# A block shared by two experts: 36 blocks in a mixture-of-experts stage where there were 39

## The chip, the cores and the metric

The kernel runs on one NeuronCore of a Trainium2 chip, written directly against the engines: TensorE (matrix products), VectorE, ScalarE, GpSimd and SyncE (SP) each have their own instruction stream, and semaphores order them. The metric is the device time of one execution in microseconds. The kernel before takes 1159.98 us, the median of 3 runs (1157.55 to 1160.27).

## The reference, cut to what matters

Two images of 256 channels and 32 x 32 pixels go through two layers. Each layer is a convolution part with a residual, then a mixture of experts over the 2048 pixels ("tokens"). The change touches the mixtures alone. In each:

```python
logits = norm(tok) @ gate_w              # [2048, 8]
pick the two best of E = 8 experts for each token, with softmax weights w1, w2
h = act(x @ w1[e] (+ b1[e]))             # 256 -> 1024; ReLU in the first layer, GELU in the second
y = h @ w2[e] (+ b2[e])                  # 1024 -> 256
tok = residual + w1 * y_first + w2 * y_second
```

All of it is float32.

## The kernel before, in words

2048 tokens with two experts each are 4096 rows. `moe(m)` (m = 0 and 1 for the two layers) has a piece on every engine. VectorE routes: it counts the tokens of each expert, gives each expert whole blocks of P = 128 rows, and computes for each row its block and its place in it. The worst case is `SLOT_BLOCKS = TOPK*NTOK//P + E - 1 = 39` blocks, and 39 are always run. TensorE turns the one-hot tables into index lists (L1469): `idx_g` (which token to gather for each slot), `idx_s` (where to scatter), and VectorE makes `btab` (the expert of each block, L1183).

Then the blocks run as a pipeline:

- **GpSimd** (`moe`, L487): gathers the 128 rows of block b from DRAM (`th_d`) into one of two buffers `xd` by an indirect DMA (L501), and scatters the results from `yb` to `y_d` (L505). In a loop, so each time it first copies the block's index column to a fixed place (L498, L524, L533).
- **SP** (`copy_w1`, L369): copies the first matrix of the block's expert, 1 MB, from the `arena`, where all experts lie, into one of two buffers `w1cur` (L373), as soon as the block two before has used its buffer. Before the first block it waits for the experts (L366) and for the routing (L367).
- **TensorE** (L1461 to L1519): `block_in` transposes the gathered rows (L1476), `up` multiplies by the first matrix into PSUM as 8 x 2 products of 128 x 128 x 128 with the weights stationary, so that the hidden layer has its features on the partitions (L1485), and `down` makes 8 products with the hidden layer stationary and 256 columns of the second matrix moving, straight from the arena at an address in a register (L1496). The order in a step is `up(b)`, `block_in(b+1)`, `down(b-1)`.
- **ScalarE** (L743 to L775): copies the transposed rows out of PSUM (L745, or L748 in the second layer), then makes the hidden layer: one ReLU of 1024 columns (L757), or 8 GELUs of 128 columns, each with its own bias column (L760).
- **VectorE** (`result`, L1196): copies the 256 result columns from PSUM to `yb` (L1203), or adds `b2` (L1205), once the scatter before has ended.

Each engine runs these as a loop of two blocks a turn, with some blocks outside (on TensorE three of 39). Behind the stage SP waits for all scatters and loads `y_d` back for the weighted sum (L390, L1220).

Other lines that are used below: L1434 is transposes in the first layer's convolution; L1546 a projection in the second layer, whose first and last parts have 64 stationary columns, two products for the two halves of the PSUM partitions in turn; L1577 a convolution with 32 stationary columns and four such quarters; L988 a product on VectorE that reads 1024 columns of PSUM; L706 an 8-column copy on ScalarE.

## Time and profile before

| | us |
|---|---|
| runs | 1157.55 to 1160.27, median 1159.98 |
| the profiled execution's own time | 1158.73 |
| its span, first to last instruction | 1156.7 |
| TensorE busy in the span | 970.2 (84%) |
| VectorE, ScalarE, GpSimd busy | 467.1, 319.4, 338.8 |
| granted TensorE clock, mean | 0.903 of full speed |

The span is what the profile shows; the execution's own time has some 2 us around it. All sums are made against this one execution. An engine that is busy is not for that reason the one that sets the time: that is read from the chain of waits that ended last, and from what stands in each stretch.

### The profile page before, as it was taken

Reading aid. Unit: us, or ns where it says so; the run is one execution under the profiler, and the core shown is the slowest. Engines: PE = TensorE matmul, PEld = TensorE weight load, DVE = VectorE, ACT = ScalarE, POOL = GpSimd, SP = SyncE. Lnnn points to the kernel's source line nnn. Section 1 sums busy time; section 2 is a strip of 40 time slices with the busy share of each in tenths; the row PEclk is TensorE's granted clock in tenths of the full one; section 3 lists DMA queues with packets and bytes.
Section 4 is the critical chain, followed back from the end, with each engine's and each line's share of the span. In section 5 each row is a group of like instructions: output and inputs, shape, how many; then the busy total and the mean of one; then the engine's idle time right before and its main releaser. Section 6 shows DMA issues by size and latency. Waiting matters only on the chain.

```text
span 1156.7 us, 18402 instructions
## 1 busy us (share of the span) xinstructions
PE 970.2 (84%) x6290; PEld 799.9 (69%) x6291; DVE 467.1 (40%) x775; ACT 319.4 (28%) x787; POOL 338.8 (29%) x427
## 2 busy tenths in 40 slices
PE   7988558999369999999994597995199999999992
PEld 5665447777259999999993332234199999999982
DVE  2934799996820000000003599978600000000004
ACT  2344112211311111111111541004344444444421
POOL 5290059930013333333323220000123333333320
PEclk8977778999769999999997699998599999999995
DMA  3049910003975555555544099858845555555526
GB/s 141 0 65 137 138 17 1 1 1 142 417 306 182 181 181 181 180 181 181 181 144 159 1 289 188 180 146 356 343 157 180 180 182 179 181 181 181 181 82 222
DMA packets 38434, 188.73 MB, mean 163 GB/s; under 512 B 6676, under 2 KB 10132, under 8 KB 25364
## 3 DMA queue, kind: packets, MB, share of 16 engines
q1 hardware_dynamic: 27100, 149.77, 39.4%
q0 software_dynamic: 8368, 30.70, 8.9%
q10 hardware_dynamic: 2928, 7.76, 2.3%
q8 instruction: 23, 0.38, 0.1%
q14 instruction: 15, 0.12, 0.0%
HBM read 72.32 MB, written 20.95 MB: 81 GB/s over the span
## 4 chain that ended last, share of the span: by engine, by line
PE 71%; DVE 15%; DMA 8%; issue 3%; ACT 2%; SPq 1%; ACTq 0%; DVEq 0%; POOL 0%; POOLq 0%
PE PS L1485 25%; PE PS L1496 23%; DVE tokens L988 7%; PE PS L1577 6%; DMA arena<-in_ex 4%; PE PS L1434 2%; PE PS L1417 2%; DVE tokens L1220 2%; PE PS L1346 2%; PE PS L1339 2%; PE PS L1476 1%; PE PS L1369 1%; PE PS L1546 1%; PE PS L1382 1%; DMA arena<-y_d 1%
## 5 line engine op out<-in xcount | busy, mean ns | idle before, releaser
L1485 PEld LDWEIGHTS PS<-blocks,tokens 128*128 128x128 f32 x2496 | 295.0, 194 | 9.4 <-issue 4.2
L1485 PE MATMUL PS<-blocks,tokens 128*128 128x128 f32 x2496 | 296.0, 278 | 4.3 <-ACT blocks L748 1.9
L1496 PE MATMUL PS<-arena,blocks 128*128 x1248 | 282.5, 379 | 1.8 <-DVE blocks L1205 0.9
L1496 PEld LDWEIGHTS PS<-arena,blocks 128*128 128x128 f32 x1248 | 231.0, 190 | 30.7 <-issue 2.6
L1434 PE MATMUL PS<-ctab,tokens 128*128 128x128 f32 x800 | 108.1, 286 | 31.8 <-DVE tokens L988 29.1
L1205 DVE TENSOR_TENSOR blocks<-PS,tokens 128x256 f32<-128x256 f32 x39 | 16.6, 424 | 279.1 <-PE PS L1496 279.1
L1203 DVE COPY blocks<-PS 128x256 f32<-128x256 f32 x39 | 16.6, 425 | 276.2 <-PE PS L1496 276.2
L1434 PEld LDWEIGHTS PS<-ctab,tokens 128*128 128x128 f32 x800 | 90.5, 145 | 49.5 <-DVE tokens L988 49.4
L988 DVE TENSOR_TENSOR tokens<-arena,PS 128x1024 f32<-128x1024 f32 x100 | 113.4, 1207 | 0.6 <-ACT PS L665 0.6
L505 POOL DMA_INDIRECT y_d<-blocks,cur_s x78 | 78.1, 1002 | 61.2 <-POOL cur_s L524 59.6
L501 POOL DMA_INDIRECT blocks<-th_d,cur_g x78 | 77.0, 987 | 61.2 <-POOL cur_g L498 57.4
L760 ACT ACTIVATE blocks<-PS,b_sb 128x128 f32<-128x128 f32 x312 | 84.9, 383 | 4.3 <-PE PS L1485 4.2
L745 ACT ACTIVATE blocks<-PS 128x256 f32<-128x256 f32 x39 | 15.0, 384 | 249.0 <-PE PS L1476 249.0
L524 POOL COPY cur_s<-idx_s 128x1 int32 x72 | 13.1, 182 | 239.3 <-DVE blocks L1203 120.6
L748 ACT ACTIVATE blocks<-PS,ln_gb 128x128 f32<-128x128 f32 x78 | 31.5, 454 | 180.7 <-PE PS L1476 180.7
L1262 DVE SCALAR_TENSOR_TENSOR arena<-arena,shared 128x870 f32<-128x870 f32 (+8 forms) x48 | 64.6, 1347 | 1.7
L491 POOL DMA_DIRECT2D th_d<-tokens x2 | 1.3, 628 | 197.6 <-ACT tokens L729 135.9
L1577 PE MATMUL PS<-arena,tokens 128*32 128x512 f32 (+1 forms) x448 | 47.6, 583 | 8.2 <-issue 8.2
L1458 PE MATMUL PS<-ctab,tokens 128*128 128x128 f32 x64 | 15.4, 425 | 44.2 <-ACT tokens L699 21.4
L1458 PEld LDWEIGHTS PS<-ctab,tokens 128*128 128x128 f32 x64 | 12.7, 224 | 46.7 <-ACT tokens L699 28.2
L1577 PEld LDWEIGHTS PS<-arena,tokens 128*32 128x32 f32 x448 | 16.0, 114 | 39.9 <-issue 37.5
L757 ACT ACTIVATE blocks<-PS 128x1024 f32<-128x1024 f32 x39 | 39.7, 1017 | 5.7 <-PE PS L1485 5.7
(243 smaller groups left out, 1021.2 us busy)
## 6 DMA issues: line engine op xcount, KB each, us to landing
tokens<-arena SPq DMA_DIRECT2D x78, 1024.0 KB, 4.8
arena<-in_ex SPq DMA_DIRECT2D x16, 2048.0 KB, 21.9
arena<-cpad_d SPq DMA_DIRECT2D x40, 304.0 KB, 10.6
arena<-y_d SPq DMA_DIRECT2D x16, 512.0 KB, 7.7
cpad_d<-arena ACTq DMA_DIRECT2D x6, 722.0 KB, 8.8
th_d<-tokens POOLq DMA_DIRECT2D x2, 2048.0 KB, 14.9
arena<-tokens ACTq DMA_DIRECT2D x20, 128.0 KB, 6.7
arena<-arena POOLq DMA_DIRECT2D x4, 600.0 KB, 20.4
```

The costliest lines, as they stand in the source:

```text
L501: nc.gpsimd.indirect_dma_start(out=xd[buf], out_offset=None, in_=th_d[m][:, :], in_offset=bass.IndirectOffsetOnAxis(ap=cur_g[:, buf:buf + ...
L505: nc.gpsimd.indirect_dma_start(out=y_d[m][:, :], out_offset=bass.IndirectOffsetOnAxis(ap=cur_s[:, 0:1], axis=0), in_=yb, in_offset=None).t ...
L748: ins = nc.scalar.activation(xT[:, k], PS[:, 0, k * P:(k + 1) * P], ACT.Identity, bias=ln_gb[:, KC + k:KC + k + 1], scale=ln_gb[:, k:k + 1])
L757: ins = nc.scalar.activation(hT[buf].rearrange("p j n -> p (j n)"), h, ACT.Relu)
L760: ins = nc.scalar.activation(hT[buf][:, j], h[:, j * P:(j + 1) * P], ACT.Gelu, bias=b1_sb[:, bass.ds(e * KH + j, 1)])
L988: V.tensor_tensor(prodA[n % 4].rearrange("p (a c) -> p a c", c=CG), xi[dx][:, qt * QT + dy:qt * QT + dy + QT, :].rearrange("p t (g c) -> p ...
L1262: V.scalar_tensor_tensor(o, iv[:, y0 + ky - 3:y1 + ky - 3, x0 + kx - 3:x1_ + kx - 3], w, o, ALU.mult, ALU.add).then_inc(s_cv, 1)
L1434: ins = T.matmul(PS[:, RING + k, j * P:(j + 1) * P], prodA[n % 4][:, j * C + k * P:j * C + (k + 1) * P], ident, is_transpose=True, start=( ...
L1458: ins = T.transpose(PS[:, i % 4, j * P:(j + 1) * P], src3[:, t, k * P:(k + 1) * P], ident)
L1485: ins = T.matmul(PS[:, 1 + 2 * buf + j // 4, (j % 4) * P:(j % 4 + 1) * P], w1cur[buf][:, k * HID + j * P:k * HID + (j + 1) * P], xT[:, k], ...
L1496: ins = T.matmul(PS[:, 5, 0:C], hT[buf][:, j], arena[:, bass.ds(e * EW + (KC * HID + j * C), C)], start=(j == 0), stop=(j == KH - 1))
L1577: ins = T.matmul(PS[g * 32:(g + 1) * 32, n % 2, 0:pairs * W].rearrange("p (y x) -> p y x", y=pairs), diag[o][4 * b + g][:, kx], stack[i % ...
```

## The change

There are now 31 whole blocks and 5 shared ones, 36 in all. Routing counts for each expert the whole blocks, and a rest of at most 64 rows becomes a half block; two half blocks of any two experts make one shared block. In the order of execution a shared block stands behind every six whole ones (positions 6, 13, 20, 27 and 34). All loops over blocks are written out, so index columns have fixed addresses and GpSimd's copies of them are gone.

A shared block runs like this. `up_rows` multiplies with the rows stationary, 64 for each expert, and 512 columns of the first matrix moving: the first expert's from the arena, the second's from `w1cur`; the two go to the lower and the upper half of the PSUM partitions. VectorE copies the 1024 hidden columns out of PSUM (`rows_out`), eight transposes (`turn_rows`) bring the features to the partitions, and from there ScalarE goes on as before, in the second layer with 16 GELUs of 64 columns. `down` again makes two products for each j, 64 stationary columns each: the first expert's second matrix from the arena, the other's from a new buffer `w2cur`, which SP fills with one more 1 MB copy. TensorE's order around a shared block p: `down(p-2)`, `up_rows(p)`, `block_in(p+1)`, `down(p-1)`, `turn_rows(p)`, `up(p+1)`, `block_in(p+2)`, `down(p)`.

```diff
-SLOT_BLOCKS = TOPK * NTOK // P + E - 1
+BIGS, PAIRED = TOPK * NTOK // P - 1, 5
+SLOT_BLOCKS = BIGS + PAIRED
+BIG_RUN = 6
+ORDER = tuple(b for i in range(PAIRED) for b in (*range(i * BIG_RUN, (i + 1) * BIG_RUN), BIGS + i)) + tuple(range(PAIRED * BIG_RUN, BIGS))
...
+        w2cur = [th[:, 0:KH * C], shared[:, 0:KH * C]]
+        hrow = th[:, E * C:E * C + HID]
...
+                def copies_for(p):
+                    i = entries_of(p)[-1]
+                    e = sp.value_load(btab[0:1, i:i + 1], min_val=0, max_val=E - 1)
+                    if p >= 2 and is_pair(p - 2):
+                        sp.wait_ge(s_rows, m * PAIRED + ORDER[p - 2] - BIGS + 1)
+                    elif p >= 2:
+                        sp.wait_ge(M[m]["h_ps"], p - 1)
+                    sp.dma_start(w1cur[p % 2], arena[:, bass.ds(e * EW, W1N)]).then_inc(M[m][f"w1cur{p % 2}"], 16)
+                    if p and is_pair(p - 1):
+                        i = entries_of(p - 1)[-1]
+                        e = sp.value_load(btab[0:1, i:i + 1], min_val=0, max_val=E - 1)
+                        if ORDER[p - 1] > BIGS:
+                            sp.wait_ge(M[m]["y_ps"], ORDER.index(ORDER[p - 1] - 1) + 1)
+                        else:
+                            sp.wait_ge(M[m]["stored"], 16)
+                        sp.dma_start(w2cur[m], arena[:, bass.ds(e * EW + W1N, KH * C)]).then_inc(s_w2, 16)
...
-                link(gather(0, 0))
-                gather_rows(0)
+                gather(0)
                 pool.wait_ge(s["routed"], 2)
...
+                gather(1)
+                for p in range(SLOT_BLOCKS):
+                    if p + 2 < SLOT_BLOCKS:
+                        pool.wait_ge(s["xT_ps"], p + 1)
+                        gather(p + 2)
+                    if p:
+                        pool.wait_ge(s["y"], p + 1)
+                        scatter(p - 1)
...
+                        n = P // len(experts_)
                         for j in range(KH):
-                            ins = nc.scalar.activation(hT[buf][:, j], h[:, j * P:(j + 1) * P], ACT.Gelu, bias=b1_sb[:, bass.ds(e * KH + j, 1)])
+                            for i, e in enumerate(experts_):
+                                ins = nc.scalar.activation(hT[buf][:, j, i * n:(i + 1) * n], h[:, j * P + i * n:j * P + (i + 1) * n], ACT.Gelu,
+                                                           bias=b1_sb[:, bass.ds(e * KH + j, 1)])
...
+                link(V.tensor_tensor(by_kind(prev2), cnt.unsqueeze(1).broadcast_to([P, 2, E]),
+                                     const("less").unsqueeze(2).broadcast_to([P, 2, E]), ALU.subtract))
+                c3 = rcmp[:, 0:2 * E * NT].rearrange("p (e j) -> p e j", e=2 * E)
+                link(V.tensor_tensor(c3, prev2.unsqueeze(2).broadcast_to([P, 2 * E, NT]),
+                                     const("steps").unsqueeze(1).broadcast_to([P, 2 * E, NT]), ALU.is_gt))
+                link(V.tensor_reduce(n2, c3, AX.X, ALU.add))
...
+                def rows_out(k):
+                    dve.wait_ge(s_rows, m * PAIRED + k + 1)
+                    V.tensor_copy(hrow, PS[:, 6:8, :].rearrange("p a b -> p (a b)")).then_inc(s_rowso, 1)
...
+                for p in range(SLOT_BLOCKS):
+                    if is_pair(p):
+                        rows_out(ORDER[p] - BIGS)
+                    if p:
+                        result(p - 1)
...
+                def up_rows(p, expert):
+
+                    pe.wait_ge(s["xT"], p + 1)
+                    pe.wait_ge(s[f"w1cur{p % 2}"], p // 2 * 16 + 16)
+                    for hf in range(2):
+                        for k in range(KC):
+                            T.matmul(PS[0:HALF, 6 + hf, :], xT[:, k, 0:HALF], arena[:, bass.ds(expert * EW + (k * HID + hf * CK), CK)],
+                                     start=(k == 0), stop=(k == KC - 1))
+                            ins = T.matmul(PS[HALF:, 6 + hf, :], xT[:, k, HALF:], w1cur[p % 2][:, k * HID + hf * CK:k * HID + (hf + 1) * CK],
+                                           start=(k == 0), stop=(k == KC - 1))
+                    ins.then_inc(s_rows, 1)
+
+                def turn_rows(p):
+                    pe.wait_ge(s_rowso, m * PAIRED + ORDER[p] - BIGS + 1)
+                    h = hidden_ps(p)
                     for j in range(KH):
+                        ins = T.transpose(h[:, j * P:(j + 1) * P], hrow[:, j * P:(j + 1) * P], ident)
+                    ins.then_inc(s["h_ps"], 1)
+
+                def down(p, expert):
+                    pe.wait_ge(s["hT"], p + 1)
+                    pe.wait_ge(s["y"], p + 1)
+                    n = P
+                    if is_pair(p):
+                        n = HALF
+                        pe.wait_ge(s_w2, (m * PAIRED + ORDER[p] - BIGS + 1) * 16)
+                    for j in range(KH):
+                        ins = T.matmul(PS[0:n, 5, 0:C], hT[p % 2][:, j, 0:n], arena[:, bass.ds(expert * EW + (KC * HID + j * C), C)],
                                        start=(j == 0), stop=(j == KH - 1))
+                        if is_pair(p):
+                            ins = T.matmul(PS[n:, 5, 0:C], hT[p % 2][:, j, n:], w2cur[m][:, j * C:(j + 1) * C],
+                                           start=(j == 0), stop=(j == KH - 1))
                     ins.then_inc(s["y_ps"], 1)
...
+                for p in range(SLOT_BLOCKS):
+                    if is_pair(p):
+                        up_rows(p, expert_of(p))
+                    else:
+                        up(p)
+                    if p:
+                        last = expert_of(p - 1)
+                    if p + 1 < SLOT_BLOCKS:
+                        pe.wait_ge(s[f"xd{(p + 1) % 2}"], (p + 1) // 2 * 16 + 16)
+                        block_in((p + 1) % 2)
+                    if p:
+                        down(p - 1, last)
+                    if is_pair(p):
+                        turn_rows(p)
```

The routing between L1129 and L1193 is rewritten in the same manner as the three instructions shown: counts, prefix sums and comparisons are made for whole blocks and half blocks together (16 columns where there were 8, 256 where there were 128), a row behind its expert's whole blocks is moved to the half block by a 128-column compare, multiply and add, the row's block comes from a rounded division (three 32-column instructions) where it was a 480-column comparison and sum, and the table of the blocks' experts has 41 entries and four more small instructions. In the second layer VectorE's `result` of a shared block is two additions on 64 partitions each.

## Rows read from the trace of the kernel before

**Rows 1.** The page, the chain that ended last: shares of the span by line.
```profile
PE PS L1485 25%; PE PS L1496 23%; DVE tokens L988 7%; PE PS L1577 6%; DMA arena<-in_ex 4%; PE PS L1434 2%; PE PS L1417 2%; DVE tokens L1220 2%; PE PS L1346 2%; PE PS L1339 2%; PE PS L1476 1%; PE PS L1369 1%; PE PS L1546 1%; PE PS L1382 1%; DMA arena<-y_d 1%
```

**Rows 2.** The chain in order of time, first stage: start us, us, what.
```profile
353.09 3.57 PE PS L1485 x32
356.66 0.22 PE PS L1476 x2
356.88 3.46 PE PS L1496 x16
```

**Rows 3.** A stretch of the first stage: length, busy PE, PEld, DVE, ACT, POOL; PEclk, DMA, GB/s.
```profile
345.85:606.67 260.82, 260.82 (x1802) 245.95 (x1802) 15.29 (x36) 46.74 (x72) 84.24 (x142) 1.00 0.50 177
```

**Rows 4.** Groups by line and form: count, busy us, mean ns, idle before.
```profile
L1485 PE MATMUL PS<-blocks,tokens 128*128 128x128 f32 x2496 | 296.0, 278 | 4.3 <-ACT blocks L748 1.9 <-DMA tokens<-arena 1.8 <-ACT blocks L745 0.6
L1496 PE MATMUL PS<-arena,blocks 128*128 x1248 | 282.5, 379 | 1.8 <-DVE blocks L1205 0.9 <-DVE blocks L1203 0.8
```

**Rows 5.** TensorE's instructions in order of time at L1546.
```profile
657.36 28.04 PE L1546 MATMUL PS<-tokens,shared 128*64 128x512 f32 x80 [0.78 <-ACT tokens L795]
```

**Rows 6.** Groups by form of L1546: 128 and 64 stationary columns, weight loads.
```profile
L1546 PE MATMUL PS<-tokens,shared 128*128 128x512 f32 x48 | 20.9, 594 | 0.0
L1546 PEld LDWEIGHTS PS<-tokens,shared 128*128 128x128 f32 x48 | 9.0, 190 | 11.8 <-issue 10.4 <-ACT arena L814 1.4
L1546 PE MATMUL PS<-tokens,shared 128*64 128x512 f32 x32 | 7.3, 598 | 0.8 <-ACT tokens L795 0.8
```

**Rows 7.** The chain in order of time: 48 transposes of L1434, 112 quarter passes of L1577.
```profile
248.58 5.58 PE PS L1434 x48
...
771.15 6.33 PE PS L1577 x112
```

**Rows 8.** ScalarE in order of time: one ReLU, four 8-column copies, eight GELUs.
```profile
293.13 0.52 ACT L706 ACTIVATE blocks<-PS 128x8 f32<-128x8 f32 x4
...
349.95 1.02 ACT L757 ACTIVATE blocks<-PS 128x1024 f32<-128x1024 f32 x1
...
894.38 2.18 ACT L760 ACTIVATE blocks<-PS,b_sb 128x128 f32<-128x128 f32 x8
```

**Rows 9.** The group of VectorE's 1024-column instructions that read PSUM.
```profile
L988 DVE TENSOR_TENSOR tokens<-arena,PS 128x1024 f32<-128x1024 f32 x100 | 113.4, 1207 | 0.6 <-ACT PS L665 0.6
```

**Rows 10.** DMA issues: count, KB each, median us from issue to landing.
```profile
tokens<-arena SPq DMA_DIRECT2D x78, 1024.0 KB, 4.8
...
y_d<-blocks,cur_s POOLq DMA_INDIRECT x78, 2.5
```

**Rows 11.** VectorE in order of time, routing of the second stage.
```profile
813.76 0.29 DVE L1142 TENSOR_TENSOR shared<-blocks,ctab 128x128 f32<-128x128 f32 x1
...
815.51 0.42 DVE L1155 TENSOR_TENSOR blocks<-blocks 128x256 f32<-128x256 f32 x1
...
819.16 1.46 DVE L1167 TENSOR_TENSOR shared<-ctab,blocks 128x1248 bf16<-128x1248 f32 x1
```

**Rows 12.** The chain in order of time: head and tail of the second stage.
```profile
830.50 0.19 POOL cur_g L498
...
830.96 5.47 DMA blocks<-th_d,cur_g
...
1126.78 0.18 POOL cur_s L533
```

**Rows 13.** The chain in order of time: head of the first stage.
```profile
282.36 43.88 DMA arena<-in_ex
...
326.95 5.08 DMA tokens<-arena
```

**Rows 14.** VectorE in order of time, end of the first stage's routing.
```profile
325.27 0.18 DVE L1190 TENSOR_SCALAR idx_g<-blocks 128x39 int32<-128x39 f32 x1
```

**Rows 15.** The page, busy time and instruction count of each engine.
```profile
PE 970.2 (84%) x6290; PEld 799.9 (69%) x6291; DVE 467.1 (40%) x775; ACT 319.4 (28%) x787; POOL 338.8 (29%) x427
```

**Rows 16.** The page, the queue with TensorE's instructions: packets, MB, share of 16 engines.
```profile
q8 instruction: 23, 0.38, 0.1%
```

More of the change, by code:

```diff
@@ L78 @@
 NEG = -1.0e30
+ROUNDER = float(3 * 2 ** 22)
 CONST_PARTS = [("ident", P), ("mean", P), ("before", P), ("ones", P), ("iota_p", P), ("iota_b", SLOT_BLOCKS),
-               ("iota_e", E), ("eye_c", CC), ("lt_e", E * E), ("steps", NT), ("tok_hi", TOPK * NT), ("tok_lo", TOPK * NT), ("dump1", 1), ("eps6", 1), ("eps5", 1), ("eps55", 1)]
+               ("gran", GRANULES), ("from_end", 2 * PAIRED), ("less", 2), ("iota_e", E), ("eye_c", CC), ("lt_e", E * E), ("steps", NT), ("tok_hi", TOPK * NT), ("tok_lo", TOPK * NT), ("dump1", 1), ("eps6", 1), ("eps5", 1), ("eps55", 1)]
 def offsets(parts):
@@ L367, in expert_weights @@
                 sp.wait_ge(M[m]["routed"], 1)
-                def copy_w1(b, buf):
-                    e = sp.value_load(btab[0:1, bass.ds(b, 1)], min_val=0, max_val=E - 1)
-                    if not (isinstance(b, int) and b < 2):
-                        sp.wait_ge(M[m]["h_ps"], b - 1)
-                    sp.dma_start(w1cur[buf], arena[:, bass.ds(e * EW, W1N)]).then_inc(M[m][f"w1cur{buf}"], 16)
-                for b in range(2):
-                    copy_w1(b, b)
+                def copies_for(p):
[14 more added lines that the diff above has]
+                        sp.dma_start(w2cur[m], arena[:, bass.ds(e * EW + W1N, KH * C)]).then_inc(s_w2, 16)
+                for p in range(2):
+                    copies_for(p)
                 if m == 0:
@@ L380, in expert_weights @@
                     sp.dma_start(shared[:, WC_N:WC_N + C], row_c.partition_broadcast(P)).then_inc(s_wc, 16)
-                with sp.Fori(1, (SLOT_BLOCKS - 1) // 2) as i:
-                    copy_w1(2 * i, 0)
-                    copy_w1(2 * i + 1, 1)
-                copy_w1(SLOT_BLOCKS - 1, 0)
+                for p in range(2, SLOT_BLOCKS):
+                    copies_for(p)
                 sp.wait_ge(M[m]["y_stored"], 16 * SLOT_BLOCKS)
@@ L506, in scatter_rows, with scatter @@
+                def scatter(p):
+                    nc.gpsimd.indirect_dma_start(out=y_d[m][:, :], out_offset=bass.IndirectOffsetOnAxis(ap=idx_s[:, ORDER[p]:ORDER[p] + 1], axis=0),
                                                  in_=yb, in_offset=None).then_inc(s["y_stored"], 16)
-                link(gather(0, 0))
-                gather_rows(0)
+                gather(0)
                 pool.wait_ge(s["routed"], 2)
-                link(gather(1, 1))
-                gather_rows(1)
-                pool.wait_ge(s["xT_ps"], 1)
@@ L528, in moe @@
-                with pool.Fori(0, (SLOT_BLOCKS - 3) // 2) as i:
-                    turn(2 * i + 1, 1)
-                    turn(2 * i + 2, 0)
-                for b in range(SLOT_BLOCKS - 3, SLOT_BLOCKS):
-                    pool.wait_ge(s["y"], b + 2)
-                    link(nc.gpsimd.tensor_copy(cur_s[:, 0:1], idx_s[:, b:b + 1]))
-                    scatter_rows()
+                gather(1)
[6 more added lines that the diff above has]
+                        scatter(p - 1)
@@ L536, in _ @@
+                pool.wait_ge(s["y"], SLOT_BLOCKS + 1)
+                scatter(SLOT_BLOCKS - 1)
             moe(0)
@@ L750, in block_in, with hidden @@
                     ins.then_inc(s["xT"], 1)
-                def hidden(b, buf):
-                    e = act.value_load(btab[0:1, bass.ds(b, 1)], min_val=0, max_val=E - 1) if m else 0
-                    act.wait_ge(s["h_ps"], b + 1)
+                def hidden(p):
+                    experts_ = [act.value_load(btab[0:1, i:i + 1], min_val=0, max_val=E - 1) for i in entries_of(p)] if m else []
+                    act.wait_ge(s["h_ps"], p + 1)
+                    buf = p % 2
                     h = PS[:, 1 + 2 * buf:3 + 2 * buf, :].rearrange("p a b -> p (a b)")
@@ L1127, in moe @@
                 link(V.tensor_tensor(w2, dlt, w1, ALU.mult))
-                nb, nbB, nbE = (rt[9][:, 8 * i:8 * i + 8] for i in range(3))
+                prev2, n2, incl = rt[9][:, 0:16], rt[9][:, 16:32], rt[8][:, 96:112]
+                lim, jump = rt[8][:, 112:120], rt[8][:, 120:128]
+                by_kind = lambda a: a.rearrange("p (v e) -> p v e", v=2)
                 upto, other = v3(rt[5]), v3(eq)
@@ L1521, in _ @@
+                down(SLOT_BLOCKS - 1, expert_of(SLOT_BLOCKS - 1))
             moe(0)
@@ L1630, in constants @@
     put("iota_b", np.arange(SLOT_BLOCKS)[None, :])
+    put("gran", np.concatenate([np.arange(BIGS), np.repeat(np.arange(BIGS, SLOT_BLOCKS), 2)])[None, :])
+    put("from_end", np.arange(2 * PAIRED)[None, ::-1])
+    put("less", HALF * np.arange(2)[None, :])
     put("iota_e", np.arange(E)[None, :] - E)
```

168 lines of the change are left out of this document (73 added, 95 removed).

## The prediction, made before the changed kernel was run

> **What bounds the kernel now.** I read the chain that ended last first, by line [rows 1]: nearly half of the span is two TensorE lines, L1485 (the first matrix of an expert) and L1496 (the second). They are the two expert stages. Then the chain in order of time inside a stage [rows 2]: one block is 3.57 us of L1485, 0.22 us for two transposes and 3.46 us of L1496, and nothing stands between them. The stretch [rows 3] says the same for all of the first stage's inner blocks: TensorE is busy in 260.82 of 260.82 us, at a granted clock of 1.00, and the DMA engines are half used. Those 260.82 us hold 36 periods, so a block costs **7.245 us**. The counts [rows 4] are 2 stages x 39 blocks x 32 and x 16 passes (a float32 product runs as two). So a block less is 7.245 us less, as long as TensorE stays the bound.
>
> **What is removed.** Three blocks a stage: 3 x 7.245 = 21.7 us, 43.5 us for both.
>
> **What the five shared blocks cost more than whole ones.**
>
> *Products.* A shared block uses the same expert arithmetic, but each product is made as two products of 64 stationary columns, one for each half of the PSUM partitions. If the two run side by side, the first matrix is 8 slots of 512 columns and the second 16 slots of 256; if one behind the other, twice that. Line L1546 has this form: 48 passes with 128 columns and 32 with 64, 512 wide [rows 6], all 80 in 28.04 us [rows 5]. A 256-wide pass of L1496 takes 3.46/16 = 0.216 us [rows 2], so a 512-wide one 0.432. Side by side, L1546 is 48 + 16 = 64 slots, 27.7 us; in a row, 80 slots, 34.6 us. It took 28.04: side by side. So the first matrix is 8 x 0.432 = 3.46 us instead of 3.57 (-0.11), and the second 16 x 0.216 = 3.46 (0). As an upper bound for narrow slots I take L1577, four quarters side by side at 256 columns: 6.33 us for 28 slots, 0.226 each [rows 7], 0.16 us more for a second matrix. I take +0.1.
>
> *Transposes.* The hidden rows come out with tokens on the partitions, and eight transposes turn them. L1434 has such transposes: 48 in 5.58 us [rows 7], 0.116 each, so 0.93 us, all on TensorE's path.
>
> *Changes between whole and half columns.* Four a shared block: into and out of the first matrix, into and out of the second. L1546 holds two of them, and 28.04 - 27.7 = 0.36 us is left over for them, 0.18 each with the tail of the last pass in it. From below the bound is 0. From above it is 0.35 us: a pass stays in the array for 594 ns [rows 6], 0.16 beyond its 0.43 us slot, and a weight load that nothing covers adds 0.19 [rows 6]. I take 0.2, the L1546 value, 0.8 us a block.
> The Trainium skill, TensorEngine Tiling (Array Packing), Key Properties, speaks against the change here: switching the tiling mode drains TensorE. By that rule alone a switch would cost the 0.16 us in which the last pass leaves the array, so 0.65 us a block and a total lower by 1.5 us; this trace's 0.18 agrees with it.
>
> Together a shared block costs 0.1 - 0.11 + 0.93 + 0.8 = about 1.72 us more than a whole one: 8.6 us a stage, 17.2 us for both.
>
> **Waits that could be new, in TensorE's order.** After a shared block's first matrix TensorE makes the next block's transposes and the second matrix of the block before, 3.7 us, then the eight transposes, then the next block's first matrix, 3.57 + 0.22 us, and only then the shared block's second matrix.
> - The row copy on VectorE (L988, also 1024 wide out of PSUM, takes 1.21 us [rows 9]) lies under those 3.7 us. VectorE's result copy of the block before stands behind it, and that is not ready before they end. Cost 0.
> - ScalarE's activation starts after the eight transposes and has 3.79 us. In the first stage it is one instruction of 1.02 us [rows 8]. In the second it becomes 16 of 64 columns for 8 of 128. Eight took 2.18 us, 0.27 each; an 8-wide one takes 0.52/4 = 0.13. Between them, 64 columns are 0.20, and 16 are 3.2 us; with an allowance of 0.4 us for two semaphores and the tail, 3.6 to 3.8. No stall, or just one: 0.1 us a block, 0.5 us in all. Upper bound: a 64-wide one costs as much as a 128-wide, 16 x 0.27 + 0.4 = 4.75, a stall of 1 us, 5 us in all.
> - SP issues a second 1 MB copy (the second expert's second matrix) behind that of the next block. Such a copy lands after 4.8 us [rows 10]. Three queued in a row need 14.4 us. The third is wanted after three pairs of transposes and second matrices, one narrow first matrix, the eight transposes and one whole first matrix: 3 x 3.68 + 3.46 + 0.93 + 3.57 = 19.0 us behind the first one's issue. Its wait, for an earlier shared block, is long satisfied, so nothing queues behind it. Cost 0. If contention made a copy 7 us, 2 us a shared block, 20 in all.
> - The scatter lands after 2.5 us [rows 10], maybe 5 behind the extra copy; a block period has room. Cost 0.
>
> **The edges of the stages.** The routing chain on VectorE is rewritten. L1142 to L1165 is 15 instructions from 813.76 to the start of L1167 at 819.16, 5.4 us [rows 11]. The new ones, priced by width with 0.03 to 0.04 us between linked ones (0.22 for up to 39 columns, by the 0.18 of [rows 14]; 0.33 for 128 and 0.45 for 256, by 0.29 and 0.42 of [rows 11]): nine narrow 2.0, four of 128 and one unlinked 1.45, four of 256 1.8, the two kept ones 0.4 and a pair of 64 0.35, together 6.0. Block one-hots shrink by 3 columns in 39 (L1167, 1.46 us: -0.1; the digit products behind it -0.2), and the owner table gets four more small steps, some 0.7 us. Sum +1.0 us (bounds 0 and +2). In the second stage all of it is on the path: the chain runs through GpSimd's index copy to the gather [rows 12]. In the first, the expert load ends at 282.36 + 43.88 = 326.24 and the first copy starts at 326.95 [rows 13], while the gather's index row was ready at 325.45 [rows 14]: 0.8 of the 1.0 is covered by the load, and 0.2 shows.
> GpSimd no longer copies an index column ahead of a gather or scatter: 0.46 us from that copy's start to the gather's [rows 12], seen by the path at the head of the second stage and at both tails: -0.46 x 3 = -1.4. Elsewhere GpSimd isn't waited for. Written-out loops: a period of two blocks contains one branch and shows no gap [rows 2], so nothing is saved.
>
> **Sum** against the profiled execution (span 1156.7, time 1158.73): -43.5 + 17.2 + 0.5 + 1.0 + 0.2 - 1.4 = -26.0, so 1132.7. That execution stands 1.25 us below the median of the runs, 1159.98; I put the forecast at **1133**.
>
> **Rivals.**
> 1. *The halves don't run side by side* (slower). In each of ten shared blocks both matrices would take double: 6.9 us more, +69, about 1202. It decides as soon as the overlap falls short by 2.6 us a block, four tenths of it. For it: here the two moving operands come from different tiles, one at an address from a register, and at 256 columns with half the array no row of before shows it. Against: L1546's 28.04 us, and L1577's quarters at 256. 4%.
> 2. *Straight code starves TensorE of instructions.* A block is 48 passes and 2 transposes, each with a weight load: 100 TensorE instructions. The code held 5 blocks a stage (2 in the loop) and now holds 36: 6200 instructions more. Of the 12,581 executed before [rows 15], 68 blocks were loop turns over code already there, so about 5800 were fetched, in 23 pieces [rows 16], 250 each: 25 pieces more. Those 23 took 0.1% of 16 engines' span, about 0.8 us each; if each new one stood open, +20 us: about 1153, and at 1.1 us each level. Against: L1546 and other straight stretches run without a gap. The Trainium skill, Runtime: NRT & Kernel Launch, Instruction fetch mechanics, says that the next piece is fetched while the current one runs; the dense straight stretches agree. 4%.
> 3. *ScalarE or the copies bind behind each shared block*: the upper bounds above, +5 and +20 us: 1138 to 1153, still faster. For it: ScalarE's margin is only 0.2 us. 12%.
> 4. The forecast's own case, 80%: 1127 to 1140, by switches of 0 (-8) or 0.35 us (+6), routing within 1 us, and the 1.3 us between runs.
>
> **Numbers.** A measurement of this kernel can tell about 0.3% (3.5 us) from no change. Cases 4 and 3 and a quarter of 2 are faster: 0.93; level takes half of 2: 0.02; the rest of 2 and case 1 are slower: 0.05. The range takes in case 4 and the nearer part of case 3: 1126 to 1144.
>
> **What would show it.** In the profile after: 72 blocks; whole blocks still 7.25 us apart; a shared one about 9.0; the chain inside it made of TensorE lines alone; first matrix near 3.5 us for 32 passes of 64 columns; copies still near 4.8 us. Wrong if the shared block's two matrices take about 7 us each (rival 1), if TensorE shows issue gaps every 2 to 3 blocks (rival 2), or if it waits for ScalarE or a copy before a shared block's second matrix (rival 3).

## The result and the profile after

The changed kernel takes **1130.38 us** (median of 4 runs, 1125.37 to 1131.04) against 1160.12 (4 runs, 1157.55 to 1161.30) of the kernel before on the same chip: a ratio of **0.9737, 95% interval 0.9705 to 0.9769**, 29.7 us less by the medians. A second series on another chip gave 1131.33 against 1162.81, 0.9724 (0.9695 to 0.9754). The forecast was 1133, with a range of 1126 to 1144. The profiled execution took 1130.19 us, its span is 1128.4 us against 1156.7, and the mean granted clock is 0.900 of full speed against 0.903, so the gain does not come from a higher clock.

First the page of the profile after: busy time and instructions by engine, the queue with TensorE's instructions, and the chain that ended last. They answer to [rows 15], [rows 16] and [rows 1].

```profile
PE 940.0 (83%) x6070; PEld 731.5 (65%) x6070; DVE 480.5 (43%) x807; ACT 311.1 (28%) x790; POOL 294.5 (26%) x259
...
q8 instruction: 51, 0.84, 0.3%
...
PE PS L1557 22%; PE PS L1526 20%; DVE tokens L992 7%; PE PS L1638 6%; PE PS L1536 3%; PE PS L1468 2%; PE PS L1451 2%; DVE tokens L1254 2%; PE PS L1380 2%; PE PS L1373 2%; PE PS L1510 2%; PE PS L1480 1%; PE PS L1403 1%; PE PS L1607 1%; PE PS L1416 1%
```

L1526 (`up`) and L1557 (`down`) are the old L1485 and L1496; L1536 is the first matrix of shared blocks. The chain is still TensorE's own, and the instruction queue fetched 51 pieces where it had 23, which shows in no gap below.

Next the chain in order of time around one shared block of the first stage (start us, us, what); compare [rows 2]. A float32 product runs as two passes, and each line of a half is one pass. L1536 and L1538 are the lower and upper half of its first matrix, L1546 the eight transposes, L1557 and L1560 the two halves of its second matrix, L1510 the transposes of gathered rows.

```profile
373.68 3.46 PE PS L1557 x16
377.13 0.57 PE PS L1536
377.71 0.01 PE PS L1538
377.71 0.42 PE PS L1536
...
380.71 0.01 PE PS L1538
380.72 0.37 PE PS L1510 x2
381.09 3.46 PE PS L1557 x16
384.55 0.87 PE PS L1546 x8
385.42 3.57 PE PS L1526 x32
388.99 0.22 PE PS L1510 x2
389.21 0.36 PE PS L1557
389.57 0.01 PE PS L1560
389.58 0.21 PE PS L1557
...
392.81 3.77 PE PS L1526 x32
```

Read it by subtraction. The first matrix takes 380.72 - 377.13 = 3.59 us, the second 392.81 - 389.21 = 3.60: the halves run side by side, and the upper half's pass ends 0.01 us behind the lower one's. A slot, the time from one pass to the next, is 0.43 us for 512 columns and 0.215 for 256, the latter as for whole columns (3.46 / 16). The four changes between whole and half columns can each be seen: the first slot is 0.57 instead of 0.42, the transposes behind the first matrix 0.37 instead of 0.22, the first slot of the second matrix 0.36 instead of 0.21, and the first matrix behind it 3.77 instead of 3.57. They cost 0.15 + 0.15 + 0.15 + 0.20 = 0.65 us. Against a whole block's 3.57 + 3.46 us, a shared one costs 0.02 + 0.14 in its matrices (a change in each included), 0.15 and 0.20 behind them and 0.87 for the transposes: **1.38 us**, where the forecast had 1.72. TensorE waits for nothing in between.

What runs beside that, in groups by form (count, busy us, mean ns, idle before) and in the DMA issues (count, KB, median us to landing):

```profile
L1221 DVE COPY tokens<-PS 128x1024 f32<-128x1024 f32 x10 | 12.2, 1224 | 31.1 <-PE PS L1538 31.1
L769 ACT ACTIVATE blocks<-PS,b_sb 128x64 f32<-128x64 f32 x80 | 16.9, 362 | 18.1 <-PE PS L1546 18.1
...
tokens<-arena SPq DMA_DIRECT2D x77, 1024.0 KB, 4.7
...
shared<-arena SPq DMA_DIRECT2D x5, 1024.0 KB, 6.2
```

The row copy takes 1.22 us (forecast 1.21 by [rows 9]); a 64-column GELU 16.9 / 80 = 0.21 us (forecast 0.20); the first matrix's copies still land after 4.7 us [rows 10], and the extra copy of the second matrix after 6.2. In the second stage ScalarE holds TensorE once, 0.10 us before the second matrix of the last shared block. The block behind it is the last of the stage, and its second matrix waits there for VectorE, which adds the shared block's two bias rows in two instructions: from one second matrix's start to the next it is 5.01 us, where the first stage has 4.41.

The heads of the two stages differ from the forecast. A head is here the stretch from the index row `idx_g`, which the gathers read, to block 1's `up`. This is the first head of the kernel before, in order of time: block 0's gather, the first two 1 MB copies, block 0's transposes and its `up`.

```profile
326.37 1.06 POOL L501 DMA_INDIRECT blocks<-th_d,cur_g  x1 [0.58 <-POOL cur_g L498]
326.95 1.86 SPq L373 DMA_DIRECT2D tokens<-arena  x2
...
329.67 0.66 PE L1476 MATMUL PS<-ctab,blocks 128*128 128x128 f32 x2 [5.35 <-DMA blocks<-th_d,cur_g]
...
332.17 5.40 PE L1485 MATMUL PS<-blocks,tokens 128*128 128x128 f32 x32 [1.83 <-DMA tokens<-arena]
```

The same after, with the index row ahead of it:

```profile
326.19 0.18 DVE L1213 TENSOR_SCALAR idx_g<-blocks 128x36 int32<-128x36 f32 x1
...
327.16 1.87 SPq L391 DMA_DIRECT2D tokens<-arena  x2
327.23 1.05 POOL L522 DMA_INDIRECT blocks<-th_d,idx_g  x1 [22.28 <-DVE idx_s L1216]
...
332.45 0.66 PE L1510 MATMUL PS<-ctab,blocks 128*128 128x128 f32 x2 [7.88 <-DMA blocks<-th_d,idx_g]
...
333.64 6.31 PE L1526 MATMUL PS<-blocks,tokens 128*128 128x128 f32 x32 [0.53 <-ACT blocks L751]
```

And the second head, before:

```profile
830.96 1.03 POOL L501 DMA_INDIRECT blocks<-th_d,cur_g  x1 [0.28 <-POOL cur_g L498]
831.21 14.23 SPq L373 DMA_DIRECT2D tokens<-arena  x3
...
836.57 0.66 PE L1476 MATMUL PS<-ctab,blocks 128*128 128x128 f32 x2 [7.27 <-DMA blocks<-th_d,cur_g]
```

and after:

```profile
818.73 0.18 DVE L1213 TENSOR_SCALAR idx_g<-blocks 128x36 int32<-128x36 f32 x1
819.19 1.02 POOL L522 DMA_INDIRECT blocks<-th_d,idx_g  x1 [6.81 <-DVE idx_g L1213]
819.67 1.78 SPq L391 DMA_DIRECT2D tokens<-arena  x2
...
822.49 0.66 PE L1510 MATMUL PS<-ctab,blocks 128*128 128x128 f32 x2 [5.37 <-DMA blocks<-th_d,idx_g]
```

A start is that of the instruction that issues the transfer. In the first head after, the first copy starts 0.07 us ahead of the gather, and the gathered rows are used 5.22 us after the gather's start. In the second the gather is 0.48 us ahead, and it takes 3.30. Before, it was the other way round: the gather was 0.58 us ahead and took 3.30 in the first stage, and in the second it was only 0.25 us ahead and took 5.61 ([rows 12] has 5.47 of it as the DMA). In the first head, block 0's `up` waited for the first copy before and for the gathered rows after, and began 1.47 us later.

**The ledger of the span.** Each row is the time between two landmarks in the trace.

| stretch | before | after | difference |
|---|---|---|---|
| routing, first ranking product to index row, each stage | 19.67 | 20.63 | +0.96, twice |
| index row to block 1's `up`, first stage | 13.06 | 14.45 | +1.39 |
| block 1's `up` to the last scatter, first stage | 280.97 | 265.54 | -15.43 |
| index row to block 1's `up`, second stage | 15.77 | 13.77 | -2.00 |
| block 1's `up` to the last scatter, second stage | 281.22 | 266.43 | -14.79 |
| all that the change doesn't touch | | | +0.6 |
| span | 1156.7 | 1128.4 | -28.3 |

### The profile page after: what moved, and what is told of

Its sections match the earlier page's. It is cut to its first block, busy times and chain, and to the rows that moved or that the text cites. A ratio compares the mean times of both kernels' runs of the same rounds, so it can differ in the third digit from the quotient of the medians.

```text
span 1128.4 us, 16437 instructions
## 1 busy us (share of the span) xinstructions
PE 940.0 (83%) x6070; PEld 731.5 (65%) x6070; DVE 480.5 (43%) x807; ACT 311.1 (28%) x790; POOL 294.5 (26%) x259
## 4 chain that ended last, share of the span: by engine, by line
PE 72%; DVE 18%; DMA 4%; issue 3%; ACT 2%; SPq 0%; DVEq 0%; ACTq 0%; POOL 0%; POOLq 0%
PE PS L1557 22%; PE PS L1526 20%; DVE tokens L992 7%; PE PS L1638 6%; PE PS L1536 3%; PE PS L1468 2%; PE PS L1451 2%; DVE tokens L1254 2%; PE PS L1380 2%; PE PS L1373 2%; PE PS L1510 2%; PE PS L1480 1%; PE PS L1403 1%; PE PS L1607 1%; PE PS L1416 1%
## 5 line engine op out<-in xcount | busy, mean ns | idle before, releaser
L1557 PE MATMUL PS<-arena,blocks 128*128 (+1 forms) x1152 | 261.2, 380 | 2.2 <-DVE blocks L1234 1.3
L1526 PEld LDWEIGHTS PS<-blocks,tokens 128*128 128x128 f32 x1984 | 234.5, 195 | 10.2 <-ACT blocks L754 3.4
L1526 PE MATMUL PS<-blocks,tokens 128*128 128x128 f32 x1984 | 237.8, 279 | 3.8 <-DMA tokens<-arena 1.9
L1557 PEld LDWEIGHTS PS<-arena,blocks 128*128 128x128 f32 (+1 forms) x1152 | 204.7, 183 | 37.2 <-issue 4.6
L526 POOL DMA_INDIRECT y_d<-blocks,idx_s x72 | 71.3, 990 | 379.4 <-DVE blocks L1234 189.9
L1234 DVE TENSOR_TENSOR blocks<-PS,tokens 128x256 f32<-128x256 f32 (+1 forms) x41 | 17.4, 424 | 240.4 <-PE PS L1557 201.0
L769 ACT ACTIVATE blocks<-PS,b_sb 128x128 f32<-128x128 f32 (+1 forms) x328 | 84.1, 385 | 18.5 <-PE PS L1546 18.1
L522 POOL DMA_INDIRECT blocks<-th_d,idx_g x72 | 69.6, 967 | 69.4 <-DVE idx_s L1216 22.3
L764 ACT ACTIVATE blocks<-PS 128x1024 f32<-128x1024 f32 x36 | 36.7, 1019 | 22.3 <-PE PS L1546 19.7
L1510 PE MATMUL PS<-ctab,blocks 128*128 128x128 f32 x144 | 28.6, 281 | 13.3 <-DMA blocks<-th_d,idx_g 13.3
```

The costliest lines, as they stand in the source:

```text
L522: nc.gpsimd.indirect_dma_start(out=xd[p % 2], out_offset=None, in_=th_d[m][:, :], in_offset=bass.IndirectOffsetOnAxis(ap=idx_g[:, ORDER[p] ...
L526: nc.gpsimd.indirect_dma_start(out=y_d[m][:, :], out_offset=bass.IndirectOffsetOnAxis(ap=idx_s[:, ORDER[p]:ORDER[p] + 1], axis=0), in_=yb, ...
L764: ins = nc.scalar.activation(hT[buf].rearrange("p j n -> p (j n)"), h, ACT.Relu)
L769: ins = nc.scalar.activation(hT[buf][:, j, i * n:(i + 1) * n], h[:, j * P + i * n:j * P + (i + 1) * n], ACT.Gelu, bias=b1_sb[:, bass.ds(e ...
L1510: ins = T.transpose(PS[:, 0, k * P:(k + 1) * P], xd[buf][:, k * P:(k + 1) * P], ident)
L1526: ins = T.matmul(h[:, j * P:(j + 1) * P], w1cur[p % 2][:, k * HID + j * P:k * HID + (j + 1) * P], xT[:, k], start=(k == 0), stop=(k == KC ...
```

## The experiments

All edits are against the kernel after unless said otherwise, and every ratio is against runs of the kernel before on the same chip.

**1. Whole blocks alone: what do the shared blocks cost together?**

```diff
-    return ORDER[p] >= BIGS
+    return False
...
-    return (BIGS + 2 * (b - BIGS), BIGS + 2 * (b - BIGS) + 1) if b >= BIGS else (b,)
+    return (BIGS + 2 * (b - BIGS),) if b >= BIGS else (b,)
```

> The changed kernel with its routing and 36 blocks, but every block run as a whole one with its first expert: the second expert of the five shared blocks is left out, and with it the narrow products, the eight transposes, the row copy and the copy of the second matrix. Theory: a shared block costs 1.39 us more than a whole one (read from the changed kernel's period of seven blocks, 52.11 against 7 x 7.245), so 1130.2 - 13.9 = 1116. By the forecast's 1.72 us: 1113. If waits around shared blocks cost more than the period shows: below 1110.

1112.31 us, ratio 0.9587 (0.9556 to 0.9618), with the second experts of the shared blocks left out. The block stretches (block 1's `up` to the last scatter) are 258.80 and 259.05 us, so the ten shared blocks cost 6.74 + 7.38 = **14.1 us**, 1.41 each, which agrees with the chain's 1.38; the second stage's 0.6 us more are TensorE's waits for ScalarE and VectorE at its end. Against the kernel before, 22.17 us are gone in each stage: three blocks of 7.245 us are 21.74, and the rest is at the tails (experiment 3).

**2. Products of one half behind those of the other: is "side by side" real, and what decides it?**

```diff
                     for hf in range(2):
                         for k in range(KC):
                             T.matmul(PS[0:HALF, 6 + hf, :], xT[:, k, 0:HALF], ...
+                    for hf in range(2):
+                        for k in range(KC):
                             ins = T.matmul(PS[HALF:, 6 + hf, :], xT[:, k, HALF:], ...
...
-                        if is_pair(p):
+                    if is_pair(p):
+                        for j in range(KH):
                             ins = T.matmul(PS[n:, 5, 0:C], hT[p % 2][:, j, n:], ...
```

> The changed kernel with the products of a shared block in another order: all of the lower half's products of a matrix, then all of the upper half's, where they alternated. The same instructions. Theory (the halves run side by side only because neighbours in the queue belong to different halves): both matrices of ten shared blocks take twice as long, 10 x (3.42 + 3.42) = 68 us more, about 1198. Rival (TensorE overlaps them in whatever order, or they never ran side by side): 1130.

1177.71 us (2 runs), ratio 1.0147 (1.0105 to 1.0190): slower than before. Each stage is 22.0 us longer, 4.4 a shared block and not 6.8. The chain in order of time has the reason (L1536 and L1540 are the halves of the first matrix, L1559 and L1563 those of the second):

```profile
381.46 2.29 PE PS L1536 x5
383.75 0.06 PE PS L1540
383.80 0.37 PE PS L1536
384.18 0.06 PE PS L1540
384.23 0.37 PE PS L1536
384.61 0.06 PE PS L1540
384.66 0.37 PE PS L1536
385.03 1.77 PE PS L1540 x5
386.81 0.37 PE PS L1510 x2
...
395.30 2.95 PE PS L1559 x13
...
398.89 2.65 PE PS L1563 x13
```

The first matrix takes 5.35 us for 3.59, the second 6.24 for 3.60. Where the streams meet, the last four passes of the lower half still run beside the first four of the upper: the lower half's fifth pass ends at 383.75 and the upper half's first at 383.80, the lower's eighth ends at 385.03, and the upper's last five are over 1.77 us later, in 0.05 us and four slots of 0.43. That makes 12 slots where alternation needs 8 and a strict sequence 16: 12 x 0.43 and the change of 0.15 are 5.31 of the 5.35 us. The second matrix has 28 for 16 and 32 in the same way. So the order of issue is what makes the halves run side by side for the whole of a matrix, and without it the shared blocks cost more than the three blocks bring.

**3. The kernel before with nothing but its loops written out** (39 whole blocks, index columns read in place): what do the loops and GpSimd's copies cost? One example of the edit, against the kernel before:

```diff
-                with pe.Fori(0, (SLOT_BLOCKS - 3) // 2) as i:
-                    step(2 * i + 1, 1)
-                    step(2 * i + 2, 0)
...
+                for i in range(1, b):
+                    step(i, i % 2)
```

> The kernel before with 39 whole blocks and its own routing, all loops over blocks written out, and the gathers and scatters reading their index column in place. Theory (blocks and transposes make the whole gain, straight code costs nothing): 1160 us less some 0.25 us at the head of the second stage and at each of the two tails, so 1159 to 1160, with the blocks 7.245 us apart and TensorE's instruction queue at about 52 pieces instead of 23. Rival 2 (straight code starves TensorE): up to 0.8 us a piece, 1160 + 23 = 1183. A third reading, that loops cost something and writing them out gave part of the gain: 1150 or less.

1155.06 us (12 runs) against 1160.16 (17 runs), ratio 0.9960 (0.9944 to 0.9975). It fetches 53 instruction pieces, more than the kernel after, and its block stretches are 280.53 and 280.94 us, 0.44 and 0.28 *shorter*: straight code does not starve TensorE, and the missing index copy at the tails is the likely gain. The head of the second stage shrank from 15.77 to 13.08 us. That makes 3.4 us of some 5. The rest was sought in a second profiled execution of each kernel.

> The kernel before with its loops written out and index columns read in place, once more with a profile, next to the kernel before. If the gain of 5 us that its runs showed has a place, the same landmarks are shorter in both executions of it than in both of the kernel before: the head of the second stage (15.77 from the index row to the second block, against 13.08) and the two tails (0.4 and 0.3). If the rest of the gain lies in stretches that the edit does not touch, it should not repeat there.

> The kernel before, unchanged, once more with a profile. It shows how far the landmarks move from execution to execution: the block stretches should be 280.97 and 281.22 us again within 0.1; the stretches around them that no edit touches (scatter of the first stage to the output projection, projection to the routing) may move by 1 to 3 us, as may the first two blocks of each stage.

| stretch | before | before again | loops out | loops out again |
|---|---|---|---|---|
| index row to block 1's `up`, first stage | 13.06 | 15.39 | 14.10 | 14.05 |
| the same, second stage | 15.77 | 15.74 | 13.08 | 13.01 |
| block stretch, first stage | 280.97 | 280.96 | 280.53 | 280.54 |
| block stretch, second stage | 281.22 | 281.22 | 280.94 | 280.94 |
| last scatter of the first stage to the output projection (no edit there) | 164.73 | 166.48 | 165.57 | 165.50 |

The 2.7 us of the second head and 0.7 us of the tails repeat. What lies beyond 3.4 us does not stand in one place: the first head and the untouched stretch move by about 2 us between executions of one kernel. The interval of the ratio (2.9 to 6.5 us) holds 3.4 us, so nothing needs a further cause, but none is excluded.

**4. What one change between whole and half columns costs:** every whole block's second matrix in two halves (the upper one with expert 0's matrix).

```diff
-                    n = P
+                    n = HALF
...
+                        if not is_pair(p):
+                            ins = T.matmul(PS[n:, 5, 0:C], hT[p % 2][:, j, n:], arena[:, KC * HID + j * C:KC * HID + (j + 1) * C],
+                                           start=(j == 0), stop=(j == KH - 1))
```

> The changed kernel with the second matrix of every whole block made in two halves of 64 stationary columns, too (the upper half with expert 0's second matrix, so the output of those rows is another). It adds two changes between whole and half columns to each of 62 whole blocks and nothing else on TensorE, if the halves run side by side. Theory (0.15 us into halves and 0.20 out of them, as read behind and in front of the shared blocks): 62 x 0.35 = 21.7 us more, about 1152. By the forecast's 0.2 a change and 0.1 for narrow slots: 62 x 0.5 = 31, about 1161. If side by side failed at 256 columns: 62 x 3.45 = 214 more.

1148.36 us, ratio 0.9888 (0.9856 to 0.9919). The chain of a whole block now:

```profile
352.67 3.77 PE PS L1526 x32
356.44 0.22 PE PS L1510 x2
356.66 0.36 PE PS L1556
...
360.26 2.76 PE PS L1526 x23
```

The period is 360.26 - 352.67 = 7.59 us instead of 7.245: **0.345 us for two changes**, with 0.36 instead of 0.21 on the way in and 3.77 instead of 3.57 on the way out. With 256 columns and half the array a slot costs nothing more. A stage grew by 8.4 us and not by 31 x 0.345 = 10.7, since a second matrix in halves next to a shared block's first matrix needs no change between them. There are five such places in a stage, 1.7 us by that price; the other 0.6 lies at the stage's end. That gave the next experiment.

**5. Shared blocks close together** (every second position from 6 on, where they stood behind every six): a shared block's first matrix then follows another's second.

```diff
-ORDER = tuple(b for i in range(PAIRED) for b in (*range(i * BIG_RUN, (i + 1) * BIG_RUN), BIGS + i)) + tuple(range(PAIRED * BIG_RUN, BIGS))
+ORDER = tuple(range(BIG_RUN)) + tuple(b for i in range(PAIRED) for b in (BIGS + i, BIG_RUN + i)) + tuple(range(BIG_RUN + PAIRED, BIGS))
```

> The changed kernel with the shared blocks at positions 6, 8, 10, 12 and 14, one behind every whole block, where there were six between them. Then the second matrix of a shared block and the first matrix of the next stand next to each other on TensorE, both in halves, and one change out of halves (0.20 us) and one into them (0.15) are gone, four times a stage. Theory: 8 x 0.35 = 2.8 us less than the changed kernel, the blocks' stretch 1.4 us shorter in each stage. Rival 3 (copies): three 1 MB copies in two blocks instead of seven in six, and SP holds the second matrix's copy until the shared block before is done; if a copy comes late, every shared block waits, 2 us or more each, and the stretch gets 8 us or more longer.

> The changed kernel once more, on the chip of the three below, so that they can be compared with it: 1130, ratio to the kernel before 0.974. If the profiles' unchanged stretches vary as between the runs so far (the convolution stretch by up to 4 us), its span can lie 3 us to either side of 1128.4; the stretch from the second block's first matrix to the last scatter should be within 0.1 us of 265.5 in the first stage and 266.4 in the second.

1126.31 us (5 runs, 1124.40 to 1129.85), ratio 0.9686 (0.9654 to 0.9718), beside 1131.33 (5 runs) for the kernel after on the same chip. The chain of its first two shared blocks:

```profile
390.12 0.36 PE PS L1557
...
393.72 0.01 PE PS L1560
393.73 0.42 PE PS L1536
```

The second block's first matrix begins at 393.73 with a slot of 0.42 us, not 0.57, and no whole-column product stands between. The block stretches are 264.36 and 264.57 us, 3.0 us less in both together. Of that, 0.7 us more came in the second stage than in the first (1.9 and 1.2): there the last shared block no longer stands at the end, where VectorE held TensorE. The other 2 us of the medians' difference have no place in the blocks and are within what executions differ by. This complete version has the lowest median here and is faster than the kernel after by what its blocks show; the intervals of the two ratios overlap.

**6. More copying:** another 0.5 MB copy ahead of each extra one, to an unused place, and `down` waits for it as well.

```diff
+                        sp.dma_start(th[:, E * C + HID:], arena[:, bass.ds(e * EW, HID)]).then_inc(s_w2, 16)
```

> The changed kernel with half a megabyte more to copy for each shared block, ahead of the second expert's second matrix and to a place that nobody reads. Theory (some 4 us of room between the third copy's landing and its use): the same time as the changed kernel, 1130, with the blocks' stretches unchanged. Rival 3 (the copies are at their limit): the shared block's second matrix, or the whole block's first matrix behind it, waits about 2.5 us, ten times: 1155.

1128.61 us, ratio 0.9713 (0.9664 to 0.9763), and block stretches of 265.54 and 266.40 us against 265.54 and 266.43. The landing times of the second expert's second matrix, which now stands behind the added copy, in us (5.9/6.1/7.2 without it):

```profile
DMA to landing us min/median/max: 6.4/6.7/8.3
```

Half a megabyte more per shared block moves nothing: copies do not bind, with at least that much room.

**7 and 8. The head of a stage.** Two kernels with the close order: in one, SP starts the first copy from a semaphore of its own, as soon as the table of experts is written, and holds the second copy until block 0's rows have been gathered; the other holds the second copy only.

```diff
-                sp.wait_ge(M[m]["routed"], 1)
+                sp.wait_ge(s_tab, m + 1)
...
+                    if p:
+                        sp.wait_ge(M[m]["xd0"], 16)
```

> As the run with the shared blocks close together, and SP starts its first copy when the table of the blocks' experts is there instead of the index row behind it (1.0 us earlier in the second stage), and holds its second copy until the first gather has landed. Theory (in the first stage the first gather takes 5.1 us instead of 3.2 because two copies start beside it): the first gather lands in under 4.5 us in the first stage, 0.5 to 1 us gained there, and 0.8 us at the head of the second stage; with the 2.8 us of the closer blocks some 4 us less than the changed kernel, 1126. If the gather's time has another cause, 1127; if holding the second copy makes the second block late, the second block starts later than now.

> The kernel with close shared blocks, and SP waits for block 0's gathered rows before it issues the second block's 1 MB copy, in both stages; one such copy still runs beside the gather in the first stage. Theory (at the head of the first stage the gather shares the DMA engines with two 1 MB copies): it lands about 3.2 us after its start instead of 5.1, up(0) starts about 1 us earlier or is held by its copy then, and the second block's copy comes some 3 us later, without delaying up(1), since up(0) takes 5 to 6 us. In the second stage, where the gather starts first, nothing changes. Total 0 to 2 us below the kernel with close shared blocks alone (1126.31), so 1124 to 1126. Rival (the gather's time is set by when the expert load ends, not by the copies): landing still 5 us, total unchanged or up to 2 us longer because up(1) waits for its copy.

1129.56 us, ratio 0.9713 (0.9683 to 0.9742), with the early first copy; 1126.97, ratio 0.9706 (0.9678 to 0.9734), with the second copy held alone. Neither gains over 1126.31. In the latter, this is the first stage in order of time:

```profile
328.57 6.45 SPq L391 DMA_DIRECT2D tokens<-arena  x2
328.63 1.05 POOL L524 DMA_INDIRECT blocks<-th_d,idx_g  x1 [22.27 <-DVE idx_s L1218]
...
333.94 0.66 PE L1512 MATMUL PS<-ctab,blocks 128*128 128x128 f32 x2 [7.96 <-DMA blocks<-th_d,idx_g]
```

The second copy starts only at 334.48, and the gather still takes 5.31 us. So my theory, that two copies side by side slow the gather, falls. In the kernel with the early table the second stage's first copy starts 0.52 us ahead of the gather, and the gather takes 5.15 us there; that head is 14.75 us long, 1.9 more than with the close order alone (12.88). What fits is **how far the gather starts ahead of the first copy**. Over both stages of the 13 executions with a profile (26 heads):

| the first 1 MB copy starts | heads | gather's start to the use of its rows, us |
|---|---|---|
| 0.47 us or more behind the gather | 16 | 2.99 to 3.33 |
| 0.25 us behind, to 0.52 ahead | 10 | 5.15 to 5.67 |

No head lies between the two groups.

## Why the forecast was right, and which steps were not

The likeliest case came about: three blocks' time gone, a small price for the shared ones, TensorE the bound. Its net of -26.0 us is -28.3 in the span. By its own steps:

| step of the forecast | forecast, us | runs, us | from |
|---|---|---|---|
| three blocks a stage | -43.5 | -43.6 | experiments 1 and 3: 2 x 22.17, less 0.44 + 0.28 at the tails |
| ten shared blocks | +17.2 | +14.1 | experiment 1 |
| ScalarE's wait | +0.5 | 0.1, once, within the 14.1 | chain after |
| routing, second stage | +1.0 | +0.96 | ledger |
| head of the first stage, "0.2 shows" | +0.2 | +2.35 (0.96 + 1.39) | ledger |
| index copies, second head and tails | -1.4 | -2.7 (-2.00 and -0.72; -3.4 in experiment 3) | ledger, experiment 3 |
| written-out loops | 0 | none seen in the blocks | experiment 3 |
| all that the change doesn't touch | 0 | +0.6 | ledger |
| sum | -26.0 | -28.3 | |

- **Removal.** "A block less is 7.245 us less" held to 0.2 us over three blocks in either stage, since TensorE stayed the bound from block to block.
- **The shared block** was mis-sized by 0.3 us, and its parts are: changes 0.65 for 0.8, narrow slots 0 for 0.1, transposes 0.87 for 0.93, first matrix -0.13 for -0.11. The changes were priced at 0.2 by L1546's 0.18, which had the last pass's tail in it; in the chain they are 0.15, 0.15, 0.15 and 0.20. A shared block comes to 7.245 + 1.38 = 8.63 us, not the forecast's 9.0. Its first matrix is 16 passes, not the 32 that the forecast's signs name. The Trainium skill, TensorEngine Tiling (Array Packing), Key Properties, says that a switch of the tiling mode drains TensorE; the estimate of 0.65 us a block that followed from it agrees with the measured 0.65.
- **Side by side** was read rightly from L1546. Experiment 2 shows what the rival was worth: it would have made the kernel slower than before, although with +44 us in the blocks in place of +69.
- **Straight code** was rightly given no price: 51 and 53 pieces were fetched without a gap in the blocks. The Trainium skill, Runtime: NRT & Kernel Launch, Instruction fetch mechanics, has the next piece fetched while the current one runs, and these traces agree.
- **Copies** had room, with half a megabyte to spare (experiment 6).
- **The step that failed is the heads.** The forecast asked when the first copy could start ("0.8 of the 1.0 is covered by the load") and how much sooner the gather could ("-0.46"), each for itself, and left out what the one does to the other. The copy did start only 0.2 us later, at 327.16 for 326.95. But the gather, 0.86 us later, fell behind it and took 5.22 us for 3.30, so block 0's `up` began 1.47 us later. The other 0.83 us of the +2.35 (less 0.05, by which that stage's routing began earlier) lie between that `up` and block 1's, which took 7.00 us for 6.17 at a lower granted clock; that the gather caused this too is not shown.
- **In the second stage** the missing index copy brought the gather from 0.71 to 0.46 us behind the index row. That is 0.25 us and not 0.46, but it put the gather far enough ahead of the first copy to save 2.3 us of landing, of which the head keeps 2.0 in all.
- **That the sum held is in part luck.** Shared blocks and ScalarE's wait came out 3.6 us lower than forecast, the first head 2.15 higher, the second head and the tails 1.3 lower, and stretches that the change doesn't touch 0.6 higher. The two heads with their routing are 0.96 + 1.39 and 0.96 - 2.00, together +1.3 us where the forecast had about +0.7: two misses of opposite sign.
- In the first stage the outcome differs between executions of one kernel. In six of the nine profiled executions with the new routing the first copy started 0.97 us behind the index row, and the gather, 1.03 or 1.04 us behind that row, was slow in all six. In the other three the copy started 0.72 us behind the end of the expert load, and the gather, 0.47 us or more ahead of it, was fast. In the second execution of the kernel after, for one, it was 0.47 us ahead and took 3.24 us. In the second execution of the kernel before it was only 0.16 us ahead and took 5.59.

Left open: the first products of a stage run at a mean granted clock of 0.73 in some executions and about 0.6 in others, between TensorE's levels of 1.2 and 2.4 GHz. From block 0's `up` to block 1's the kernel after took 7.00 us at 0.63 in the first stage where the kernel before took 6.17 at 0.73. A late gather mostly went with the lower value, but in the second stage the kernel after had 0.64 with an early one. Why the gather lands so differently when the copy follows it by 0.25 us and by 0.47 was not settled either.

## What to carry to other kernels

Where an engine is the bound from block to block, cut whole blocks and price the special ones from the chain: slots at full rate, plus 0.15 to 0.20 us for each change between whole and half columns, so put such blocks next to each other. Issue the two halves in turn, product by product. At a stage's head look at how far apart two transfers start, and not only at when each may start: here a quarter of a microsecond decided over two of the gather's landing.

## What the runs showed of the hardware that was not expected

- TensorE's passes for one half of the PSUM partitions ran beside those for the other even where the program had all of one half's ahead of the other's, but only four of them: 12 slots for 8 + 8 passes, 28 for 16 + 16 (experiment 2). The upper half's first pass ended at 383.80 us, ahead of the lower half's last three, which stand before it in the program.
- A gather of 128 rows of 1 KB took 3.0 to 3.3 us where it started 0.47 us or more ahead of the first 1 MB copy, and 5.2 to 5.7 where it started 0.25 us ahead or less, even with the second copy held back (experiments 7 and 8).
